# Combine's last addition on GpSimd, and a new order of the work within a batch

### Which function is being tuned?

```python
# mixer
ew = exp(w_bias * local_mask); ek = exp(k)
y = sigmoid(q) * einsum('ts,nsd->ntd', ew, ek * v) / einsum('ts,nsd->ntd', ew, ek)
h = layernorm(y @ out_w + out_b + x) * ln_g + ln_b
# differential attention, 8 heads of 32, on layernorm(h)
scores = einsum('bqhif,bkhif->ibhqk', qs, ks_) * scale     # i = 0, 1
atts = softmax(scores, axis=-1)
att = atts[0] - diff_weight * atts[1]
o = einsum('bhqk,bkhe->bqhe', att, vs)
normed = o * rsqrt(mean(o * o, over heads and features) + eps) * norm_w
h = h + (normed @ Wo.T + bo) * (1 - diff_weight)
# feed-forward on layernorm(h), activations and weights rounded to 8-bit steps
xq = fake_quant(x); g = silu(xq @ Wg.T) * (xq @ Wu.T)
h = h + fake_quant(g) @ Wd.T
```

### What was edited?

`combine` no longer multiplies all of `osum` by the factors and then adds the halves. It multiplies the first half by its factors, and the second half by its factors and the weight, and signals `osum_read` with that; the waits for this product and for `wo_done` leave VectorE. A new GpSimd function `join` adds the two halves into `ot` and signals `combined`. `attend` and `sums` wait for `osum_read` in place of `combined`. The order of the parts in a tick is new on every engine, and the boundary of a tick lies at another place on each (`b0` to `b4` are ages 0 to 4). Head and tail are now lists of their own, in the loop's order without the parts of batches that do not exist. On ScalarE the loop lists `third_hat`, `first_hat` and `second_hat` after the exponentials 1, 4 and 7. The diff is cut to the functions and to the loop's order on VectorE, GpSimd and TensorE.

```diff
                         ve.wait_ge(S["av_done"], at(b, 8, 4 * g + 4))
-                        link(nc.vector.tensor_tensor(tt[:], osum[:, 0, :], rr[:], ALU.mult))
-                        if some(back(b, 2)):
-                            ve.wait_ge(S["wo_done"], at(back(b, 2), 1, 1))
-                        nc.vector.scalar_tensor_tensor(ot[:, b[1] % 2, g, :], tt[:, L:2 * L], dwb[:, 1:2], tt[:, 0:L],
-                                                       ALU.mult, ALU.add).then_inc(S["combined"], 1)
+                        if b[0] is not None or 2 * b[1] + g > 0:
+                            ve.wait_ge(S["combined"], at(b, 2, g))
+                        nc.vector.tensor_tensor(tt[:, 0:L], osum[:, 0, 0:L], rr[:, 0:L], ALU.mult)
+                        nc.vector.scalar_tensor_tensor(tt[:, L:2 * L], osum[:, 0, L:2 * L], dwb[:, 1:2], rr[:, L:2 * L],
+                                                       ALU.mult, ALU.mult).then_inc(S["osum_read"], 1)
 
...
                         if u % 4 == 0 and (b[0] is not None or 2 * b[1] + g > 0):
-                            pe.wait_ge(S["combined"], at(b, 2, g))
+                            pe.wait_ge(S["osum_read"], at(b, 2, g))
                         for h in range(HG):
                             c = (g * HG + h) * DH
...
                         if i == 0 and (b[0] is not None or 2 * b[1] + g > 0):
-                            pe.wait_ge(S["combined"], at(b, 2, g))
+                            pe.wait_ge(S["osum_read"], at(b, 2, g))
                         for h in range(HG):
                             last = mm(osum[h * DH:(h + 1) * DH, 1, g * L:(g + 1) * L], ones[:, i, :], ps2[:, m % 2, h, :],
...
+                    def join(b, g):
+
+                        pool.wait_ge(S["osum_read"], at(b, 2, g + 1))
+                        if some(back(b, 2)):
+                            pool.wait_ge(S["wo_done"], at(back(b, 2), 1, 1))
+                        nc.gpsimd.tensor_tensor(ot[:, b[1] % 2, g, :], tt[:, 0:L], tt[:, L:2 * L], ALU.add
+                                                ).then_inc(S["combined"], 1)
...
+                    def tick(t, ring):
+
+                        b0, b1, b2, b3, b4 = [back(t, age) for age in (0, 1, 2, 3, 4)]
+                        third_norm(b4)
+                        drain_values(ring, b0)
+                        rest_of(b1, 0, 1)
+                        drain_max(ring, b2, 13)
+                        drain_max(ring, b2, 14)
+                        rest_of(b1, 1, 0)
+                        drain_max(ring, b2, 15)
+                        combine(b3, 1)
+                        split_max(ring, b2, 1)
+                        largest(b4)
+                        mix(b0, 0, 1)
+                        mix(b0, 1, 0)
+                        combine(b2, 0)
+                        first_norm(b0, 0)
+                        drain_max(ring, b1, 0)
+                        drain_max(ring, b1, 1)
+                        drain_max(ring, b1, 2)
+                        drain_max(ring, b1, 3)
+                        drain_max(ring, b1, 4)
+                        drain_max(ring, b1, 5)
+                        drain_max(ring, b1, 6)
+                        drain_max(ring, b1, 7)
+                        split_max(ring, b1, 0)
+                        second_norm(b0)
+                        drain_max(ring, b1, 8)
+                        add_attention(b3, 1)
+                        drain_max(ring, b1, 9)
+                        drain_max(ring, b1, 10)
+                        drain_max(ring, b1, 11)
...
+                    def tick(t, ring):
+
+                        b0, b1, b2, b3, b4 = [back(t, age) for age in (0, 1, 2, 3, 4)]
+                        join(b4, 1)
+                        pair_sum(b3, 1)
+                        root_mean_square(b4)
+                        residual_bias(b0)
+                        scales_of(0, b1, "ln")
+                        join(b3, 0)
+                        first_affine(b1)
+                        keep(b1)
+                        scales_of(1, b1, "ln2")
+                        pair_sum(b3, 2)
+                        pair_sum(b3, 3)
+                        weigh_values(ring, b0)
+                        scales_of(2, b4, "ln3")
+                        low_part(b1, 0)
+                        low_part(b1, 1)
+                        pair_sum(b2, 0)
...
+                    def tick(t, ring):
+
+                        b0, b1, b2, b3, b4 = [back(t, age) for age in (0, 1, 2, 3, 4)]
+                        pe.wait_ge(S["h2_ready"], at(b4, 1, 1))
+                        turn_x1(b1, 1)
+                        scores(b2, 0)
+                        keys_values(ring, b0)
+                        project_q(b1, 1)
+                        maximum(ring, b2, 13)
+                        pe.wait_ge(S["v_copied"], at(b2, 1, 1))
+                        project_k(b1, 0)
+                        maximum(ring, b2, 14)
+                        scores(b2, 1)
+                        sums(b3, 2)
+                        maximum(ring, b2, 15)
+                        sums(b3, 3)
+                        scores(b2, 2)
+                        queries(ring, b0)
+                        pe.wait_ge(S["qk_rest"], at(b1, 2, 1))
+                        mixed(b0, 0, 1)
+                        scores(b2, 3)
+                        pe.wait_ge(S["qk_rest"], at(b1, 2, 2))
+                        mixed(b0, 1, 0)
+                        sums(b2, 0)
+                        turn_row(ring, b2, 1)
+                        attend(b2, 0)
+                        pe.wait_ge(S["y_ready"], at(b0, 2, 1))
+                        turn_attended(b3, 1)
+                        attend(b2, 1)
+                        attend(b2, 2)
+                        sums(b2, 1)
+                        attend(b2, 3)
+                        project_out(b0, 0)
+                        scores(b2, 4)
+                        maximum(ring, b1, 0)
+                        maximum(ring, b1, 1)
+                        project_wo(b3, 1)
+                        maximum(ring, b1, 2)
+                        scores(b2, 5)
+                        maximum(ring, b1, 3)
+                        pe.wait_ge(S["h0_ready"], at(b0, 1, 1))
+                        turn_x2(b4, 0)
+                        maximum(ring, b1, 4)
+                        maximum(ring, b1, 5)
+                        attend(b2, 4)
+                        maximum(ring, b1, 6)
+                        scores(b2, 6)
+                        maximum(ring, b1, 7)
+                        attend(b2, 5)
+                        maximum(ring, b1, 8)
+                        scores(b2, 7)
+                        turn_row(ring, b1, 0)
+                        pe.wait_ge(S["x2T_copied"], at(b4, 1, 1))
+                        project_v(b1, 0)
+                        maximum(ring, b1, 9)
+                        maximum(ring, b1, 10)
+                        attend(b2, 6)
+                        maximum(ring, b1, 11)
+                        attend(b2, 7)
...
@@ -1236,7 +1869,7 @@
                     nc.vector.tensor_tensor(ewt[:], ewt[:], msk[:].bitcast(U8), ALU.mult).then_inc(s_ew, 1)
 
 
-                    schedule(ve, tick, chain, 2 * NK + 3 + NG * 4 + NG)
+                    schedule(ve, head, tick, tail, chain, 2 * NK + 3 + NG * 3 + NG)
 
```

More of the change, by code:

```diff
@@ L75, in __init__ @@
         self.past = []
+        self.plan = {}
     def enter(self, what, b):
@@ L133, with schedule @@
 FIRST, LAST = 5, 14
-TAIL = 4
+B = [(None, c) for c in range(NB)]
+FIRST_FILLS = [("kv first", 0), ("kv second", 0), ("q first", 0), ("q second", 0), ("kv first", 1), ("kv second", 1),
[13 rows of a table added]
 FILLS = [("kv first", 0), ("kv second", 0), ("max 13", 2), ("max 14", 2), ("max 15", 2), ("q first", 0),
          ("q second", 0), ("turn 1", 2), ("max 0", 1), ("max 1", 1), ("max 2", 1), ("max 3", 1), ("max 4", 1),
-         ("max 5", 1), ("max 6", 1), ("max 7", 1), ("max 8", 1), ("max 9", 1), ("turn 0", 1), ("max 10", 1),
+         ("max 5", 1), ("max 6", 1), ("max 7", 1), ("max 8", 1), ("turn 0", 1), ("max 9", 1), ("max 10", 1),
          ("max 11", 1), ("max 12", 1)]
[L150 to L159, removed]
+LAST_FILLS = [("kv first", 15), ("kv second", 15), ("max 13", 13), ("max 14", 13), ("max 15", 13), ("q first", 15),
[7 rows of a table added]
+def schedule(eng, head, tick, tail, chain=None, links=0):
     ring = Ring()
[L165 to L168, removed]
+    for what, c in FIRST_FILLS:
+        ring.enter(what, (None, c))
+    head(ring)
     rounds = (LAST + 1 - FIRST) // 2
@@ L178, in schedule @@
         for t in range(FIRST, FIRST + 2):
-            tick((k, t), ring_fills((k, t), ring), ring)
+            for what, age in FILLS:
+                ring.enter(what, back((k, t), age))
+            tick((k, t), ring)
         if chain:
@@ L184, in schedule @@
     ring.leave(rounds)
-    peeled(LAST + 1, NB + TAIL)
+    for what, c in LAST_FILLS:
+        ring.enter(what, (None, c))
```

(247 more changed lines are left out.)

1051 lines of the change are left out of this document (694 added, 357 removed), and 20 rows, old and new, of tables (FIRST_FILLS, LAST_FILLS).

### What does the profiler show before the change?

How to read it: one execution, slowest core, us unless ns; L and a number is a source line. 1 busy time by engine, 2 the same in 40 slices (tenths; PEclk the granted TensorE clock), 3 DMA queues, 4 the chain that set the end, 5 groups by cost and what they waited for, 6 DMA issues and landing times. The chain is left out here.

```text
span 730.4 us, 14037 instructions
## 1 busy us (share of the span) xinstructions
PE 613.1 (84%) x4483; PEld 371.7 (51%) x4490; DVE 597.3 (82%) x1051; ACT 382.9 (52%) x729; POOL 414.1 (57%) x443
## 2 busy tenths in 40 slices
PE   4366889999999989899999999998987974788397
PEld 3244546565666656565656566665654542222143
DVE  3936587989899898989898988989897773799876
ACT  2342445364636455464636463644645353788684
POOL 5132466585667667675757666676757363476100
PEclk9657799999999999999999999999999996899699
DMA  8306253443527162534445461616152400000024
GB/s 222 112 4 172 74 131 118 87 149 75 162 53 175 42 161 72 130 113 89 129 73 154 77 166 36 173 51 151 58 117 92 84 2 1 0 1 0 1 87 144
DMA packets 95461, 68.22 MB, mean 93 GB/s; under 512 B 5056, under 2 KB 95168, under 8 KB 95424
## 3 DMA queue, kind: packets, MB, share of 16 engines
q1 hardware_dynamic: 95424, 67.75, 35.8%
HBM read 38.11 MB, written 29.36 MB: 92 GB/s over the span
## 5 line engine op out<-in xcount | busy, mean ns | idle before, releaser
L1046 DVE TENSOR_REDUCE nm<-rg 128x2 f32<-128x512 f32 x256 | 164.0, 683 | 29.4 <-PE rg L443 28.9
L808 ACT ACTIVATE pr<-ex 128x512 f32<-128x512 f32 x256 | 138.5, 596 | 92.2 <-PE ex L443 92.1
L1299 POOL TENSOR_TENSOR pair<-pr 128x1024 f32<-128x1024 f32 x64 | 151.1, 2363 | 62.0 <-ACT pr L808 61.2
L443 PE MATMUL rg<-kst,qst 96*128 96x256 bf16 x512 | 92.6, 282 | 22.0 <-DVE nm L1046 21.9
L443 PE MATMUL osum<-pr,vs 128*32 128x256 f32 x1024 | 78.6, 393 | 21.0 <-DVE ot L1075 21.0
L443 PE MATMUL ex<-qst,kst 98*128 98x256 bf16 x512 | 78.9, 275 | 1.7 <-issue 0.8
L443 PEld LDWEIGHTS rg<-kst,qst 96*128 96x128 bf16 x512 | 40.3, 98 | 76.0 <-DVE nm L1046 65.8
L443 PE MATMUL gen<-ewt,ekv 128*128 128x256 f32 x256 | 64.9, 400 | 1.5 <-POOL ekv L1291 1.5
L1269 POOL TENSOR_SCALAR var<-mv 128x2 f32<-128x2 f32 x48 | 9.2, 192 | 93.5 <-DVE mv L1027 92.3
L1075 DVE SCALAR_TENSOR_TENSOR ot<-tt,dwb 128x256 f32<-128x256 f32 x32 | 59.2, 1850 | 2.0
L443 PEld LDWEIGHTS ex<-qst,kst 98*128 98x128 bf16 x512 | 44.6, 97 | 27.4 <-ACT pr L808 15.6
(11 more groups left out here) (143 smaller groups left out, 1221.7 us busy)
## 6 DMA issues: line engine op xcount, KB each, us to landing
split_scratch<-spl SPq DMA_DIRECT2D x32, 384.0 KB, 2.9
qst<-split_scratch SPq DMA_DIRECT2D x32, 384.0 KB, 5.6
kst<-split_scratch SPq DMA_DIRECT2D x32, 384.0 KB, 7.4
split_scratch<-spl SPq DMA_DIRECT2D x32, 256.0 KB, 3.0
xts<-in_xt SPq DMA_DIRECT2D x16, 256.0 KB, 2.7
xns<-in_xn SPq DMA_DIRECT2D x16, 256.0 KB, 3.0
split_scratch<-spl SPq DMA_DIRECT2D x32, 128.0 KB, 2.2
out_h<-x2t SPq DMA_DIRECT2D x8, 512.0 KB, 3.0
```

Of the source, the lines that this page charges most:

```text
L443: return nc.tensor.matmul(o, a, b, start=start, stop=stop)
L808: nc.scalar.activation(pr[:, u % 4, 2 * half:2 * half + 2, :], ex[:, half, :], ACT.Exp, scale=float(FH) ** -0.5).then_inc(S["exp_done"], 1)
L1046: nc.vector.tensor_reduce(nm[:, b[1] % 2, j // 4 % 2, c:c + 2], rg[:, n % 2, :].rearrange("p (s k) -> p s k", s=2), AX.X, ALU.max, negate= ...
L1299: nc.gpsimd.tensor_tensor(ps2[:, m % 2], pr[:, 2 * m % 4], pr[:, 2 * m % 4 + 1], ALU.add).then_inc(S["pair_ready"], 1)
```

### What were the times without the change?

| | before |
|---|---|
| time, median of 3 (range) | 732.77 us (732.31 to 737.92) |
| the profiled execution: time, span | 732.26 us, 730.4 us |
| TensorE busy | 613.1 us (84%) |
| VectorE busy | 597.3 us (82%) |
| GpSimd busy | 414.1 us (57%) |
| ScalarE busy | 382.9 us (52%) |

### What was predicted before the run?

The prediction took TensorE to set a batch once VectorE is lighter. It counted 1.5 us per batch over some 13 batches, about 20 us, plus 2 us in the tail, for 711 us, range 696 to 727 us.

### Did it help?

Slower: a run takes 9.0% more time than it did.

The kernel after takes 800.84 us (median of four runs, 798.72 to 804.87), against 734.87 us for the kernel before on the same chip: a ratio of 1.090, with a 95% interval of 1.083 to 1.097. It is 66 us slower, where 22 us less was forecast.

The account below looks back on a forecast made before the run.

Parts of the forecast that it names:

- The split of the addition: Per group of heads, VectorE loses 2.65 us and gains about 0.95 us; GpSimd gains 1.3 us per batch.
- What the split gives: Pipeline of batches: 1.5 us less per batch, at most 2.4 us because TensorE then sets the batch.
- The rival, given 741 us: Pipeline: the new order makes exponentials or GpSimd's in-order list the wait, 0.6 us per batch after the saving; no separate chance.
- The 20 us for the pipeline: Pipeline of batches: 1.5 us saved per batch over some 13 batches, about 20 us.
- 2 us for the tail: Combines in the tail, where TensorE is busy 23.8 of 40 us and waits on chains of single steps: 2 us saved.

### Why was the prediction wrong?

- **The main cause.** The kernel got slower through the order in which SyncE issues the transfers, which the change rewrote too. For each batch SyncE writes the split parts of queries and keys to a scratch, loads them back as four stacks of 384 KB, loads the next x (two transfers of 256 KB), and loads a row of maxima of 8 KB without which the scores cannot start. The change moved the load of x from ahead of the writes to behind the stacks, and the load of the row from ahead of the stacks to behind stacks and x. With these two moves undone and all else of the change kept, the kernel took 746.1 us in place of 800.8 us, which is 55 of the 66 us; with x alone put back it took 761.9 us. In the changed kernel TensorE waited 3.4 us per batch for the row, then worked at a granted clock of 0.58 in the 3.7 us behind one such wait (the mean of the steady stretch before was 1.00); x made GpSimd wait 5.4 us per batch. In one batch the row was ready at 333.64 us and issued at 337.24 us, and the scores that need it began at 342.94 us. The Trainium skill, "DMA: Bandwidth & Descriptors", section "Queues, rings and completion order", says that each DMA engine takes the descriptors of a ring in order; the row's 5.7 us from issue to use, right behind about 2 MB of loads, agree with that.

- **The step that failed.** The prediction put the new order into its sum at nothing. It took the compute engines' busy time and the waits of the kernel before as all that could change, and costed no list of transfers. The new order cost 96 us against the split of the addition alone (800.8 against 704.9 us): the new place of x and row 55 us, the rest of it 41 us. The trace of the kernel before could have warned: row and x cost no wait there, but the row was issued within 0.1 us of its copy (327.95 and 327.98 us), just ahead of 1.5 MB of stacks, and the scores that need it began 4.8 us later, at 332.81 us. A transfer without a wait may have no slack. With that one transfer put behind the stacks and nothing else changed, the kernel before took 851.1 us, 118 us more.

- **The split of the addition: right.** The prediction took 2.65 us per group of heads off VectorE (the addition and the product over 512 columns) and put 0.95 us on it (two products over 256 columns). Measured were 1.96 + 0.69 us off and 0.475 + 0.425 us on; GpSimd's addition took 0.73 us, where 0.64 us was forecast. With the split alone, in the old order of the work, VectorE's busy time fell from 30.5 to 27.0 us per batch, where 30.1 to 26.7 us was forecast, and the kernel took 704.9 us against 733.4 us.

- **What the split gives: under-sized.** The prediction counted 1.5 us per batch, with 2.4 us as the most that TensorE's work allows. A batch went from 33.81 us (the prediction had 33.3 us, from 300 us and nine batches) to 31.49 us with the split alone, 2.3 us: TensorE then had 297 of 300 us of work, and nearly all its idle time was gone. The 20 us for the pipeline and 2 us for the tail should have been 28 us in all.

- **The rival, given 741 us, was half right.** It named the exponentials and GpSimd's in-order list, blocked by an addition behind a long pair sum (GpSimd's sum of two sets of exponentials, 2.4 us). GpSimd's list did block, but on x from the queue, and the exponentials behind it: with the row alone moved forward in the changed kernel, x came later still, ScalarE waited 7.9 us per batch for the scales, and the kernel took 840.7 us. The addition on GpSimd costs nothing by itself, as the 704.9 us of the split alone in the old order show.

- **What is left.** With the queue's two moves undone the changed kernel is still 41 us slower than the split alone in the old order. TensorE is idle 25.8 of 300 us there, 12.7 us of it for the mixed values before the heads' transposes and 6.1 us for stacks. Moving VectorE's mixes and split back into their old order made it 758.9 us. Which other list is to blame was not separated, so the cause of these 41 us stays open.

### What carries over to other kernels?

When an order changes, cost the transfer queue like an engine: for each small transfer that gates a compute step, write down when its source is ready, what is issued ahead of it, how many bytes those are, and when its consumer starts. A wait on the issuing engine delays every transfer behind it as well, so moving one load forward can make another late: here the row forward alone cost 40 us, and row and x together gave back 55 us. A gain on one engine and a new order are better run apart, since the order hid a gain of 4%.

### What did the runs show of the hardware that was not expected?

The addition that was moved was long because it waited for GpSimd. In the kernel before, VectorE's additions and GpSimd's pair sums that overlap them:

```profile
394.97 1.83 DVE L1075 SCALAR_TENSOR_TENSOR ot<-tt,dwb 128x256 f32<-128x256 f32 x1
404.57 1.99 DVE L1075 SCALAR_TENSOR_TENSOR ot<-tt,dwb 128x256 f32<-128x256 f32 x1
...
605.00 0.48 DVE L1075 SCALAR_TENSOR_TENSOR ot<-tt,dwb 128x256 f32<-128x256 f32 x1
```

```profile
394.18 2.34 POOL L1299 TENSOR_TENSOR pair<-pr 128x1024 f32<-128x1024 f32 x1
...
403.93 2.35 POOL L1299 TENSOR_TENSOR pair<-pr 128x1024 f32<-128x1024 f32 x1 [3.52 <-ACT pr L808]
```

The first two additions end 0.28 us after the pair sum does (396.80 and 396.52 us, 406.56 and 406.28 us), though one began 0.79 us and the other 0.64 us behind its start. The last one of the kernel, at 605.00 us, meets no work of GpSimd and takes 0.48 us. So of the 1,958 ns that an addition took on average about 1.5 us was waiting. Whether the wait went with the addition depended on the order. With the split alone in the old order, the cast of 16 columns kept its 0.17 us. In the changed kernel, with its new order, it took 0.83 us on average from 200 to 500 us: the one that began at 251.29 us took 1.21 us and ended 0.04 us behind a pair sum (252.50 and 252.46 us). VectorE's products that read PSUM took 425 and 475 ns in both. The Trainium skill, "SBUF — State Buffer", section "SBUF: two separate sides", states that VectorE and GpSimd share a pair of ports as an exclusive lock, held for a whole instruction, against a VectorE instruction with two SBUF inputs or in a two-port mode. The additions' rows, with two SBUF inputs, agree; which mode the cast ran in, no row shows.
